# A graph layer with retrieved experts: ScalarE's exponential and gelu behind the fourth pair's scores, and the first tile's residual sum ahead of the weights' means

## The chip, the core and the metric

The program runs on one core of a Trainium2 chip. The core's engines have queues of their own and meet through semaphores: TensorE (PE in the profile; PEld are its weight loads) multiplies, VectorE (DVE) and ScalarE (ACT) work elementwise, GpSimd (POOL) does small things and issues the gathers, SyncE (SP) issues the plain transfers. The metric is the time of one execution on the device in microseconds. The median of three runs before the change is 1159.55 us.

## What is computed

The input is a set of 1250 nodes with 512 features and a list of 21,250 edges. A graph convolution and a linear attention are added to the nodes; then each node picks experts by product keys and adds their output. Cut to what matters:

```python
xn = _layernorm(x)
h = layer_norm(xn, gamma, beta)
mean = segment_sum(h[src], dst) / max(cnt, 1)              # neighbours
gnn = relu(mean @ W_l.T + b_l + h @ W_r.T) + xn
x = x + gnn + linear_attention(xn) @ proj_weight.T + proj_bias
y = _layernorm(x)
q = layernorm_per_head(y @ Wq.T + bq) * ln_g + ln_b         # 8 heads of 256
s0, s1 = q0n @ keys0n.T, q1n @ keys1n.T                     # 2 x 256 scores a head
sc0, ix0 = top_k(s0, 16); sc1, ix1 = top_k(s1, 16)
fs, pos = top_k(sc0[:, None] + sc1[None, :], 16)            # the best 16 sums
w = softmax(fs)
inner = y @ expert_down[fi].T                               # fi from ix0 + ix1
x = x + sum_k gelu(inner) * w * expert_up[fi]
```

The chosen indices are below 512, so only 512 experts are kept on the core: `inner` is a dense product with all of them, and the 16 weights of a head are spread over them with one-hot products.

## The kernel before, in words

The nodes are cut into ten tiles of 125. In a first stage each tile is normed, multiplied with the five first weights, and three bf16 planes of its rows are stored to DRAM; R, x and the queries of the attention are spilled. Then, tile by tile, the rows of a tile's neighbours are gathered from the planes, three groups of six gathers of 128 rows (`gather_first`, `gather_second`, `gather_rest` on GpSimd). There is one buffer for each of the six, and a gather waits until TensorE has used what lies in its buffer (`slots_free`). TensorE sums the rows of a group with one-hot matrices that VectorE writes (`onehots`), all three groups into one bank (`sum_first`, `sum_second`, `sum_rest`).

What goes from engine to engine for tile m: ScalarE copies the sums out (`sums_out`, into `gnn`), and waits before that for `x1_ready` of tile m − 1, as `gnn` is still read until then. VectorE divides and adds R and x (`add_neighbours`), and weighs the attention's queries (`attend`). TensorE projects them (`project`), ScalarE copies the projection out (`projection_out`), and VectorE adds it to `gnn` (`sum_up`, line 859): that is the tile's residual sum, kept in `x1`, with its mean and variance. GpSimd turns the variance into an inverse deviation (`inverse_deviation`).

Each engine's order is written out by hand: a prologue, then rounds i = 0 to 9 by `iterations`. The prologue gathers tiles 0 to 2. In it VectorE also takes the means of the expert queries' weights (`means_of_weights`, four reductions, line 875) and subtracts them (`center_weights`, two pairs of instructions, line 886). GpSimd's prologue has `inverse_deviation(m - 1)` behind `gather_rest(m)`.

In round i, n = i + 1 is the tile whose scores are made, m = i + 3 the one that is gathered (rounds 0 to 6), and p = i − 1 the one that is finished; in round 0 there is no p. The scores of a tile come in four pairs of heads, j = 0 to 3. TensorE transposes a pair's queries, ScalarE scales and shifts them (`affine(n, j)`, L558), TensorE multiplies them with the keys (L1279), ScalarE copies the scores out (`scores_out`, L568), and GpSimd squares the queries for their norms (`squares`, L411). GpSimd's `gather_rest(m)` stands behind `squares(n, 2)`. Among these ScalarE spreads codes (`spread_codes`, L584), applies gelu to the inner products of tile n (`activate`, L577) and the exponential of tile i (`exponentials`, L594). Gelu and the exponential each need their table, loaded by an `ACT_TABLE_LOAD` of the same line where the other was in use. VectorE sorts scores, waits for the exponential (`exp_out`) ahead of the softmax's sum (L982), sorts a head of the next tile, and waits for the query norms (`norms_out`, L932).

The order in ScalarE's `scores(n, cur, p, m)` from the third pair on, and that of VectorE's prologue, are what the change touches.

Of the kernel before, what the change touches and what calls it, by code (L numbers as in the profile page):

```python
# [6 lines left out]
def build(nc, x, src_cols, dst_cols, dst_rows, w_first, w_proj, w_ffn, e_up, cols_in, b_l, proj_b, bq, keys, out):  # L7
# [38 lines left out]
    with ctx:  # L46
# [431 lines left out]
        def _(act):  # L478
# [74 lines left out]
            def affine(n, j):  # L553
                act.wait_ge(tr_ps, n * 4 + (j + 1))
                act.wait_ge(s_ps, n * 8 + (2 * j + 1))
                act.wait_ge(v2_ready, n * 4 + (j + 1))
                for f in range(2):
                    last = nc.scalar.activation(  # L558
                        vT[:, f, :, :], ps[:, 2, 2 * T * f:2 * T * f + 2 * T].rearrange("p (h t) -> p h t", h=2),
                        ACT.Identity, scale=lgc[:, f:f + 1], bias=lbc[:, f:f + 1])  # L560
                last.then_inc(vT_ready, 1)

            def scores_out(n, j, cur):
                for h in (2 * j, 2 * j + 1):
                    if cur is not None:
                        act.wait_ge(topk_done, cur * 8 + (h + 1))
                    act.wait_ge(s_ps, n * 8 + (h + 2))
                    nc.scalar.activation(sc[:, h, :, :],  # L568
                                         ps[0:T, 3 + h % 2, :].rearrange("p (f e) -> p f e", f=2), ACT.Copy)\
                        .then_inc(sc_ready, 1)  # L570

            def activate(n, p):
                if p is not None:
                    act.wait_ge(G_ready, n)
                act.wait_ge(inner_ps, n + 1)
                act.sem_inc(gelu_open, 1)
                nc.scalar.activation(gelu2[:, ds(n % 2, 1), :], ps[:, 5:6, 0:4 * T], ACT.Gelu)\  # L577
                    .then_inc(gelu_ready, 1)
# [17 lines left out]
            def scores(n, cur, p, m):  # L596
                affine(n, 0)
                scores_out(n, 0, cur)
                square(n, 2)
                if p is None and cur is not None:  # L600
                    spread_codes(cur, 0)
                    spread_codes(cur, 1)
                affine(n, 1)
                normalize(n, 2)
                if p is not None:
                    finish(p)
                scores_out(n, 1, cur)
                square(n, 3)
                if p is None and cur is not None:
                    spread_codes(cur, 2)  # L610
                    spread_codes(cur, 3)
                affine(n, 2)
                normalize(n, 3)
                if p is None and cur is not None:
                    exponentials(cur)
                if p is not None:
                    for q in range(4):
                        spread_codes(cur, q)
                activate(n, p)
                scores_out(n, 2, cur)  # L620
                if p is not None:
                    exponentials(cur)
                affine(n, 3)
                scores_out(n, 3, cur)
                if m is not None:
                    sums_out(m)
                    denominators_out(m)
# [47 lines left out]
        def _(dve):  # L675
# [7 lines left out]
            def clear_steps(n):  # L683
                dve.wait_ge(dve_step, n)
                dve.sem_clear(dve_step)
# [138 lines left out]
            def onehots(m):  # L824
                first = dve.value_load(bounds[0:1, 0, ds(m, 1)], min_val=0, max_val=NC)
                groups = dve.value_load(bounds[0:1, 1, ds(m, 1)], min_val=0, max_val=GROUPS_MAX)
                before = dve.value_load(bounds[0:1, 2, ds(m, 1)], min_val=0, max_val=GROUPS_MAX * NT)
                with dve.Fori(0, groups) as n:
                    k = before + n
                    slot = k % RING  # L830
                    dve.wait_ge(slots_free, k * GC + 1)
                    nc.vector.tensor_tensor(  # L832
                        D1[:, ds(slot, 1), :, :].rearrange("p a u n -> p (a u) n"),
                        iotaN[:, ds(m * T, E)].unsqueeze(1).to_broadcast([E, GC, E]),
                        ecol[:, ds(first + n * GC, GC)].unsqueeze(2).to_broadcast([E, GC, E]), ALU.is_equal)\
                        .then_inc(onehots_ready, 1)
# [14 lines left out]
            def attend(m, need, done):  # L851
                dve.wait_ge(den_out, m + 1)
                dve.wait_ge(q_loaded, m * 16 + 16)
                k = done(nc.vector.reciprocal(den, den))
                need(k)
                nc.vector.tensor_tensor(pin, qm, den, ALU.mult).then_inc(pin_ready, 1)
# [40 lines left out]
            count = [0]  # L897

            def done(ins):
                count[0] += 1  # L900
                ins.then_inc(dve_step, 1)
                return count[0]
# [131 lines left out]
            def prologue():  # L1034
                onehots(0)
                dve.wait_ge(spilled, 48 * NT)
                done(nc.vector.tensor_copy(iotaL, iotaN[:, 0:LO].unsqueeze(2).to_broadcast([128, LO, 64])))
                for r in range(TK):
                    nc.vector.memset(place_code[:, 0, r:r + 1], float(CODE * OFF[r]))
                need(done(nc.vector.tensor_scalar(place_code[:, 1, :], iotaN[0:T, 0:TK], float(CODE), None, ALU.mult)))  # L1040
                for a in (lo16, hi16, wh16, wl16, fs_rows[96:TP, :], fi_rows[96:TP, :]):
                    last = nc.vector.memset(a, 0.0)
                last.then_inc(iotas_ready, 1)
                dve.wait_ge(iotas_ready, 1)
                onehots(1)
                add_neighbours(0, need, done)
                attend(0, need, done)
                onehots(2)
                clear_steps(count[0])
                count[0] = 0  # L1050
                means_of_weights()
                sum_up(0, need, done)
                clear_steps(count[0])
                count[0] = 0
                center_weights((0, 1))
                add_neighbours(1, need, done)
                attend(1, need, done)
                norm_x1(0, True)
                center_weights((2, 3))
                sum_up(1, need, done)  # L1060
                add_neighbours(2, need, done)
                attend(2, need, done)
                sort_scores(0, 0)
                norm_x1(1)
                for h in range(1, H):
                    sort_scores(0, h)
                norms_out(0)
                clear_steps(count[0])
                count[0] = 0
# [384 lines left out]
```

## Time and profile before

| | before |
|---|---|
| median of three runs (lowest to highest) | 1159.55 us (1157.61 to 1162.73) |
| profiled execution, its own time | 1154.73 us |
| its span, first to last instruction | 1152.9 us |
| TensorE busy | 924.3 us, 80% |
| VectorE busy | 784.5 us, 68% |
| GpSimd busy | 411.7 us, 36% |
| ScalarE busy | 310.9 us, 27% |
| TensorE's mean granted clock (1 is full speed) | 0.86 |
| the chain that ended last | PE 59%, issue 12%, DVE 10%, ACT 7%, DMA 6%, POOL 4% |

The page's shares are averages over the first stage (to about 230 us), the prologue (to about 415 us) and the rounds. To see which wait ends last in a stage one reads that stage's timeline: start of an instruction, its length, its engine and line, what it writes and reads, and in brackets how long the engine stood idle just before it and what released it.

### The profile page before, as it was taken

How to read it: one execution, taken by the hardware profiler on the slowest of the kernel's cores; microseconds unless marked ns; L12 is line 12 of the kernel's file. 1: busy time of each engine (PE TensorE's matmuls, PEld its weight loads, DVE VectorE, ACT ScalarE, POOL GpSimd, SP SyncE). 2: the span in 40 equal slices, each digit the busy share in tenths (PEclk: the TensorE clock that was granted, in tenths of full speed). 3: DMA queues.
4: the chain of work that ended last, by engine and by line, in shares of the span. 5: the costliest groups of instructions: out<-in, count | busy, mean ns of one | idle time of the engine just before them, and what ended most of it. 6: DMA issues, size and time to landing. Idle time of an engine off the chain costs nothing.

```text
span 1152.9 us, 15879 instructions
## 1 busy us (share of the span) xinstructions
PE 924.3 (80%) x4698; PEld 582.4 (51%) x4725; DVE 784.5 (68%) x2683; ACT 310.9 (27%) x631; POOL 411.7 (36%) x481
## 2 busy tenths in 40 slices
PE   3899999946617988997997979979979799694606
PEld 1556565612202645655664656556647566473404
DVE  3543343132182667698997997989979989989891
ACT  1121211100000544125143152251342523525020
POOL 3022121036355235535445265355463622312000
PEclk9999999968859998898798798987988888877656
DMA  7521111287537004332333243333223400000000
GB/s 241 153 88 59 53 67 45 76 317 223 187 112 240 31 4 133 129 100 83 109 95 104 86 146 117 106 89 109 92 82 112 147 27 10 1 10 1 10 0 9
DMA packets 29962, 109.66 MB, mean 95 GB/s; under 512 B 4003, under 2 KB 7447, under 8 KB 28479
## 3 DMA queue, kind: packets, MB, share of 16 engines
q0 software_dynamic: 14400, 70.79, 19.5%
q1 hardware_dynamic: 14539, 37.18, 9.7%
q10 hardware_dynamic: 948, 0.79, 0.3%
q8 instruction: 35, 0.57, 0.2%
q14 instruction: 40, 0.33, 0.1%
HBM read 94.65 MB, written 14.08 MB: 94 GB/s over the span
## 4 chain that ended last, share of the span: by engine, by line
PE 59%; issue 12%; DVE 10%; ACT 7%; DMA 6%; POOL 4%; POOLq 1%; SPq 0%; DVEq 0%; ACTq 0%
PE ps L1244 10%; PE ps L1339 10%; PE ps L1113 10%; PE ps L1196 6%; DMA arena<-planes,islot 5%; PE ps L1279 4%; PE ps L1224 4%; PE ps L1138 3%; ACT arena L584 3%; PE ps L1347 3%; POOL arena L375 2%; PE ps L1288 2%; DVE arena L914 1%; DVE side L913 1%; DMA arena<-in_x 1%
## 5 line engine op out<-in xcount | busy, mean ns | idle before, releaser
L375 POOL DMA_INDIRECT arena<-planes,islot x180 | 209.8, 1166 | 84.4 <-issue 50.4
L1244 PE MATMUL ps<-wbig,xnT 128*125 128x512 f32 x320 | 148.1, 606 | 4.7 <-ACT xnT L537 4.7
L1196 PE MATMUL ps<-arena 128*128 128x512 bf16 x513 | 137.8, 407 | 3.2 <-issue 1.7
L1279 PE MATMUL ps<-knT,side 128*125 128x256 f32 x320 | 91.0, 435 | 55.6 <-ACT side L558 55.6
L1339 PE MATMUL ps<-arena 128*128 128x16 f16 (+1 forms) x1260 | 118.5, 243 | 20.8 <-issue 12.8
L1339 PEld LDWEIGHTS ps<-arena 128*128 128x128 f16 x1260 | 118.2, 232 | 25.9 <-issue 17.7
L1279 PEld LDWEIGHTS ps<-knT,side 128*125 128x125 f32 x320 | 67.6, 217 | 74.7 <-ACT side L558 58.0
L1244 PEld LDWEIGHTS ps<-wbig,xnT 128*125 128x125 f32 x320 | 59.6, 192 | 74.4 <-issue 66.8
L411 POOL TENSOR_TENSOR side<-side 128x500 f32<-128x500 f32 x40 | 42.3, 1058 | 137.3 <-ACT side L558 136.7
L332 POOL TENSOR_TENSOR rs<-rs,minus_half 125x2 f32<-125x2 f32 (+1 forms) x60 | 42.8, 714 | 132.1 <-DVE rs L702 110.2
L832 DVE TENSOR_TENSOR arena<-iotaN,ecol 128x768 f16 x30 | 27.4, 959 | 76.0 <-PE ps L1196 60.2
L568 ACT ACTIVATE arena<-ps 125x512 f32<-125x512 f32 x80 | 46.7, 598 | 108.8 <-PE ps L1279 108.2
L1193 PE MATMUL ps<-onesb,arena 128*128 128x1 bf16 x180 | 31.2, 174 | 52.1 <-DMA arena<-planes,islot 50.7
L1113 PE MATMUL ps<-wbig,xnT 128*125 128x512 f32 x160 | 72.8, 599 | 0.0
L1193 PEld LDWEIGHTS ps<-onesb,arena 128*128 x180 | 18.6, 104 | 97.5 <-issue 86.4
L913 DVE FIND_INDEX8 side<-side,arena 125x8 uint32<-125x256 f32 x160 | 67.1, 420 | 0.0
L909 DVE MAX8 side<-arena 125x8 f32<-125x256 f32 x160 | 59.2, 412 | 11.2 <-ACT arena L568 10.9
L914 DVE MATCH_REPLACE8 arena<-side,arena 125x256 f32<-125x256 f32 x160 | 65.6, 410 | 0.0
L921 DVE FIND_INDEX8 side<-side,arena 125x8 uint32<-125x256 f32 x160 | 65.1, 420 | 0.0
L1196 PEld LDWEIGHTS ps<-arena 128*128 x540 | 42.0, 101 | 41.1 <-issue 11.5
L584 ACT ACTIVATE arena<-side 125x1600 int16<-125x1600 f32 x40 | 58.3, 1539 | 16.3 <-POOL side L423 16.3
L918 DVE MAX8 side<-arena 125x8 f32<-125x256 f32 x160 | 59.6, 414 | 0.0
(215 smaller groups left out, 1611.1 us busy)
## 6 DMA issues: line engine op xcount, KB each, us to landing
wbig<-in_w_first SPq DMA_DIRECT2D x5, 1024.0 KB, 14.9
wbig<-in_w_ffn SPq DMA_DIRECT2D x5, 1024.0 KB, 13.7
planes<-arena SPq DMA_DIRECT2D x10, 375.0 KB
arena<-planes,islot POOLq DMA_INDIRECT x180, 4.7
R_kept<-arena SPq DMA_DIRECT2D x10, 250.0 KB
x_kept<-arena SPq DMA_DIRECT2D x10, 250.0 KB
q_kept<-arena SPq DMA_DIRECT2D x10, 250.0 KB
arena<-q_kept SPq DMA_DIRECT2D x10, 250.0 KB, 5.1
```

What stands on the lines that cost most here:

```text
L375: nc.gpsimd.indirect_dma_start(rows[:, u, :], None, planes[:, :], bass.IndirectOffsetOnAxis(ap=islot[:, s, u:u + 1], axis=0)).then_inc(row ...
L584: nc.scalar.activation(cirep[:, a, :, :], ci[:, a, :].unsqueeze(3).to_broadcast([T, 2, C, TK]), ACT.Copy)\
L909: k = [done(nc.vector.max(v[:, 0:8], x)) for x, v, p in pairs]
L913: nc.vector.max_index(p[:, 0:8], v[:, 0:8], x)
L914: k2.append(done(nc.vector.match_replace(x, v[:, 0:8], x, LOWEST)))
L918: k.append(done(nc.vector.max(v[:, 8:16], x)))
L921: last = nc.vector.max_index(p[:, 8:16], v[:, 8:16], x)
L1113: last = nc.tensor.matmul(ps[0:T, bank, :], lhs[:, k, :], w[:, k, :], start=(k == 0), stop=(k == KC - 1))
L1196: last = nc.tensor.matmul(ps[:, 7, :], d_ap, rows[:, u, D * j:D * j + D], start=False, stop=False, skip_group_check=True)
L1244: nc.tensor.matmul(ps[0:T, j % 2, :], yT[:, k, :], WqT[:, j, k, :], start=(k == 0), stop=False)
L1279: last = nc.tensor.matmul(ps[0:T, 3 + h, NK * f:NK * f + NK], vT[:, f, h, :], knT[:, f, :], start=True, stop=True)
L1339: last = nc.tensor.matmul(ps[:, 5 + q // 32, 16 * (q % 32):16 * (q % 32) + 8 * a], Lh_flat[:, q::64], Hh[:, part, :, 0:a, q].rearrange("p ...
```

## The change

In ScalarE's `scores`, gelu (`activate`) moves from ahead of the third pair's copies to the end, and in the rounds that have a p the exponential moves from ahead of the fourth pair's `affine` to behind its copies. The fourth pair's scale and shift and its copies thereby stand directly behind the third pair's copies. In VectorE's prologue, `sum_up(0)` moves from behind `means_of_weights` to ahead of `onehots(2)`, and one clearing of the step counter goes with it.

```diff
@@ ScalarE, scores(n, cur, p, m) @@
                 if p is not None:
                     for q in range(4):
                         spread_codes(cur, q)
-                activate(n, p)
                 scores_out(n, 2, cur)
+                affine(n, 3)
+                scores_out(n, 3, cur)
                 if p is not None:
                     exponentials(cur)
-                affine(n, 3)
-                scores_out(n, 3, cur)
+                activate(n, p)
                 if m is not None:
                     sums_out(m)
                     denominators_out(m)
@@ VectorE, prologue @@
                 add_neighbours(0, need, done)
                 attend(0, need, done)
+                sum_up(0, need, done)
                 onehots(2)
                 clear_steps(count[0])
                 count[0] = 0
                 means_of_weights()
-                sum_up(0, need, done)
-                clear_steps(count[0])
-                count[0] = 0
                 center_weights((0, 1))
```

ScalarE's program in round 2, from the code spreads (L584) to the copy of the gathered sums (L522), before the change. L568 are score copies, L558 the scale and shift, L577 gelu, L594 the exponential:

```order
L584 ACTIVATE arena<-side 125x1600 x4
L577 ACT_TABLE_LOAD
L577 ACTIVATE arena<-ps 128x500
L568 ACTIVATE arena<-ps 125x512 x2
L594 ACT_TABLE_LOAD
L594 ACTIVATE arena<-arena 125x128
L558 ACTIVATE side<-ps,cols 128x250 x2
L568 ACTIVATE arena<-ps 125x512 x2
L522 ACTIVATE arena<-ps 125x512
```

The same place on ScalarE with the change:

```order
L584 ACTIVATE arena<-side 125x1600 x4
L568 ACTIVATE arena<-ps 125x512 x2
L558 ACTIVATE side<-ps,cols 128x250 x2
L568 ACTIVATE arena<-ps 125x512 x2
L594 ACT_TABLE_LOAD
L594 ACTIVATE arena<-arena 125x128
L577 ACT_TABLE_LOAD
L577 ACTIVATE arena<-ps 128x500
L522 ACTIVATE arena<-ps 125x512
```

The four instructions of the exponential and of gelu, two of them table loads, moved behind both pairs' copies, and the exponential now precedes gelu.

VectorE's program in the prologue, behind `attend(0)` (L854, L856), as a piece of the difference; L825 is the start of `onehots(2)`:

```order
 L854 RECIPROCAL arena<-arena 128x500
 L856 TENSOR_TENSOR xnT<-arena 128x500
+L862 TENSOR_TENSOR x<-arena 125x512
+L865 BN_STATS bn<-x 125x6
+L867 BN_AGGR mv<-bn 125x2
+L869 TENSOR_SCALAR x1rstd<-mv 125x1
+L870 COPY x1mean<-mv 125x1
 L825 TENSOR_LOAD bounds
 L825 ISA x2
```

The five instructions of `sum_up(0)` now stand ahead of the third tile's one-hot matrices. Further on in VectorE's prologue, between the reductions (L875) and the first pair of `center_weights` (L886):

```order
 L875 TENSOR_REDUCE wmean<-wbig 128x4x2 x4
 L879 TENSOR_SCALAR wmean<-wmean 128x32
-L685 ISA
-L862 TENSOR_TENSOR x<-arena 125x512
-L865 BN_STATS bn<-x 125x6
-L867 BN_AGGR mv<-bn 125x2
-L869 TENSOR_SCALAR x1rstd<-mv 125x1
-L870 COPY x1mean<-mv 125x1
 L685 ISA
 L886 TENSOR_TENSOR wbig<-wbig,wmean 128x2048 x2
```

They are gone from there, with one clearing (L685); the centering follows the means directly.

## Rows read from the trace of the kernel before

**Rows 1.** Timeline of TensorE in the prologue: start, length (us), instruction, [idle before].
```profile
306.22 0.81 PE L1196 MATMUL ps<-arena 128*128 128x512 bf16 x3
...
325.60 0.20 PE L1185 MATMUL ps<-zero 1*128 1x24 f16 x1 [10.62 <-ACT cnt L523]
```
**Rows 2.** Timeline of GpSimd in the prologue; L375 are the gathers' issues.
```profile
283.74 1.09 POOL L375 DMA_INDIRECT arena<-planes,islot  x1 [0.30 <-issue]
...
308.34 0.95 POOL L375 DMA_INDIRECT arena<-planes,islot  x1 [0.30 <-issue]
326.18 2.55 POOL L397 TENSOR_TENSOR x1rstd<-x1rstd,minus_half 125x1 f32<-125x1 f32 x1 [16.89 <-DVE x1mean L870]
...
331.48 1.04 POOL L375 DMA_INDIRECT arena<-planes,islot  x1 [0.94 <-POOL islot L370]
...
336.58 3.07 POOL L375 DMA_INDIRECT arena<-planes,islot  x1 [0.30 <-issue]
339.95 1.90 POOL L375 DMA_INDIRECT arena<-planes,islot  x1 [0.31 <-issue]
...
363.40 0.58 POOL L397 TENSOR_TENSOR x1rstd<-x1rstd,minus_half 125x1 f32<-125x1 f32 x1
...
365.08 1.03 POOL L375 DMA_INDIRECT arena<-planes,islot  x1 [0.95 <-PE ps L1196]
```
**Rows 3.** Timeline of VectorE in the prologue.
```profile
283.93 3.27 DVE L854 RECIPROCAL arena<-arena 128x500 f32<-128x500 f32 x1
...
314.81 8.86 DVE L875 TENSOR_REDUCE wmean<-wbig 128x8 f32<-128x2048 f32 x4
...
324.10 0.69 DVE L862 TENSOR_TENSOR x<-arena 125x512 f32<-125x512 f32 x1 [0.20 <-DVE wmean L879]
...
336.54 4.49 DVE L886 TENSOR_TENSOR wbig<-wbig,wmean 128x2048 f32<-128x2048 f32 x2
```
**Rows 4.** Timeline of ScalarE in the prologue.
```profile
305.56 0.60 ACT L533 ACTIVATE arena<-ps 125x512 f32<-125x512 f32 x1 [22.68 <-PE ps L1224]
```
**Rows 5.** Timeline of ScalarE in round 2.
```profile
606.20 1.28 ACT L577 ACT_TABLE_LOAD   x1
...
607.98 1.08 ACT L568 ACTIVATE arena<-ps 125x512 f32<-125x512 f32 x2
609.08 1.28 ACT L594 ACT_TABLE_LOAD   x1
...
610.59 0.99 ACT L558 ACTIVATE side<-ps,cols 128x250 f32<-128x250 f32 x2
```
**Rows 6.** Timeline of TensorE in rounds 1 (540) and 2.
```profile
540.17 0.17 PE L1193 MATMUL ps<-onesb,arena 128*128 128x1 bf16 x1
...
611.64 3.78 PE L1279 MATMUL ps<-knT,side 128*125 128x256 f32 x8 [6.37 <-ACT side L558]
...
618.88 0.17 PE L1193 MATMUL ps<-onesb,arena 128*128 128x1 bf16 x1
```
**Rows 7.** Timeline of GpSimd in the same rounds, each tile's last gather.
```profile
535.11 0.95 POOL L375 DMA_INDIRECT arena<-planes,islot  x1 [0.30 <-issue]
...
612.61 0.95 POOL L375 DMA_INDIRECT arena<-planes,islot  x1 [0.30 <-issue]
```
**Rows 8.** The page: a group (busy, mean ns, idle), and the gathers (us to landing).
```profile
L832 DVE TENSOR_TENSOR arena<-iotaN,ecol 128x768 f16 x30 | 27.4, 959 | 76.0 <-PE ps L1196 60.2
...
arena<-planes,islot POOLq DMA_INDIRECT x180, 4.7
```
**Rows 9.** Timeline of VectorE in round 2, and in round 7 (999).
```profile
612.64 0.28 DVE L982 TENSOR_REDUCE side<-arena 125x8 f32<-125x128 f32 x1
...
622.84 0.17 DVE L932 TENSOR_SCALAR side<-ps 125x16 f32<-125x16 f32 x1 [4.39 <-PE ps L1288]
...
999.05 0.17 DVE L932 TENSOR_SCALAR side<-ps 125x16 f32<-125x16 f32 x1
```
**Rows 10.** Busy time by stretch: stretch, us, PE, PEld, DVE, ACT, POOL, granted clock, DMA.
```profile
612.00:616.00 4.00, 3.76 (x11) 2.63 (x12) 3.86 (x12) 1.09 (x2) 2.29 (x3) 0.52 0.79 261
```

## The prediction

> **What bounds the kernel now.** I read the page first (its shares stand in the table above): TensorE is the busiest engine, VectorE next, and the chain that ended last runs mostly over TensorE, with pieces of "issue" and of waiting for gathers. That is an average over stages, so I went on to the timelines of the two places that the diff touches.
>
> The first is the prologue, where tiles 0 to 2 are gathered and summed before the rounds begin. There TensorE stands still for 10.62 us at 325.60, at the opening of tile 2's sums [rows 1], and GpSimd for 16.89 us before it may take tile 0's inverse deviation [rows 2]. Both wait for one thing. VectorE runs `sum_up(0)` only at 324.10, after the four reductions of `means_of_weights`, 8.86 us from 314.81, and those stand behind the third group of `onehots(2)` [rows 3]. ScalarE may not overwrite `gnn` with tile 1's sums before `x1_ready`, and GpSimd has no gather of tile 2 in flight, because `inverse_deviation(0)` stands ahead of `gather_first(2)` in its program. What ends the stall last is `sum_up(0)`, and its input is there early: ScalarE's `projection_out(0)` begins at 305.56 and takes 0.60 [rows 4].
>
> The second is the rounds i = 1 to 8. In round 2 TensorE waits 6.37 us for ScalarE's `affine(n, 3)` [rows 6]. On ScalarE four spreads of codes, gelu with its table, the third pair's scores, and the exponential with its table come ahead of it [rows 5].
>
> **The prologue, part 2 of the change.** `sum_up(0)` now follows `attend(0)`. It can start when `projection_out(0)` ends, 305.56 + 0.60 = 306.16. From its first instruction to GpSimd's start took 326.18 − 324.10 = 2.08 us [rows 2, 3], so GpSimd could go on at 308.24. But it is still issuing tile 1's gathers until 308.34 + 0.95 = 309.29 [rows 2]; so the wait of 16.89 us is gone and GpSimd's own queue is next. For the following tile it needs 365.08 − 363.40 = 1.68 us from the inverse deviation to the first gather [rows 2]. First gather of tile 2: 309.29 + 1.68 = 310.97 instead of 331.48, **20.5 us earlier**. Its row slot is free, as TensorE used it at 306.22 + 0.81 [rows 1]. ScalarE and TensorE are ready too: TensorE's wait began at 325.60 − 10.62 = 314.98, and the first rows land about 4.7 us after their issue [rows 8], at 315.7.
>
> What is new beside these gathers? VectorE's work. One pair of `center_weights` ran beside the gathers before: the issue at 336.58 took 3.07 and the one at 339.95 took 1.90, against 0.95 for an undisturbed one [rows 2], so a pair of 4.49 us [rows 3] costs 2.12 + 0.95 = 3.1 us, or 0.68 us per us. Now both pairs run beside gathers, since the first one follows the reductions at about 324: **−3.1 us**. The three instructions of `onehots(2)`, 0.96 each [rows 8], also read two tensors; two of them now follow `sum_up(0)` and meet the start of the gathers, the third comes near 314 as before: 3 × 0.96 × 0.68 = **−2.0 us**. The reductions, 8.86 us, fell into GpSimd's idle time, so no row shows how they get on with it. The bounds are nothing and 8.86 × 0.68 = 6.0 us. The nearest row is another instruction with one input, the reciprocal of 3.27 us from 283.93, under which an issue at 283.74 took 1.09 [rows 2, 3]; I take 0 and keep 6.0 for the range. Sum: 20.5 − 3.1 − 2.0 = **15.4 us**, between 9.4 and 20.5.
>
> The Trainium skill, "SBUF — State Buffer", section "Who interferes with whom", says that a VectorE reduction never contends with GpSimd on this chip, and that a tensor_tensor does not hold up a DMA's descriptors although it reads both operands from SBUF, which the page marks as inferred. Its first half is the value taken; by its second half both deductions would vanish and the prologue would give 20.5 us, but the issues of 3.07 and 1.90 us under `center_weights` speak against that, and the rows decide.
>
> Two things could eat the gain before the rounds. TensorE's `project(1)` needs `attend(1)`, which ends ahead of the second pair of `center_weights`, at about 336.54 − 2.08 = 334.5, as `sum_up(0)` no longer stands ahead of it; there TensorE may stop for a us or two, but the third group's gathers are then in flight, so 0. And `body(0)` needs the centered weights: they are ready by 336.54 + 4.49 = 341.03 even at their old time [rows 3], while tile 2's gathers are issued over 363.40 − 331.48 = 31.9 us [rows 2], to about 342.9. So this costs nothing. From there on it is the same chain, earlier.
>
> **The rounds, part 1.** In front of `affine(n, 3)` gelu and its table load go, 607.98 − 606.20 = 1.78 us, and the exponential and its load, 610.59 − 609.08 = 1.51 us [rows 5]: TensorE's last pair of scores would start 3.3 us earlier, at 608.35 instead of 611.64 [rows 6]. Then it needs tile m's gathered rows, and these do not come earlier, since `gather_rest` hangs on `squares(n, 2)`, ahead of all this. In round 2 the last issue is at 612.61 and TensorE's use of it at 618.88; in round 1 at 535.11 and 540.17 [rows 6, 7]. That is 6.27 and 5.06 us, the largest and the smallest of the six rounds 1 to 6. With 4.7 us to landing [rows 8] 1.6 and 0.4 us are left. I take 0.9 us a round, near the middle of these two; bounds are 0, if landings are slower there than the median, and 3.3: 6 × 0.9 = **5.4 us**.
>
> Rounds 7 and 8 have no gather but gain nothing: in round 7 VectorE comes to `norms_out` at 999.05 without any wait [rows 9], so VectorE sets the pace there. Rounds 0 and 9 have the exponential at its old place; two more table loads arise (gelu and exponential now alternate strictly), in rounds 1 and 9, 1.28 us each, behind other work: 0.
>
> Where the exponential is late: TensorE's last scores take up to 3.78 us [rows 6] and the copy behind them half of 1.08, 0.54 [rows 5]; from 608.35 that puts its end at 612.7, the exponential's at 614.2 (1.51 us more) and gelu's at 616.0 (1.78 more). VectorE wants the exponential at 612.64 [rows 9], so it stops 1.6 us. It is covered: VectorE idles 4.39 us later in the round before `norms_out` [rows 9], 3.5 with TensorE 0.9 earlier. Queued behind gelu on ScalarE is `sums_out(m)`, for which TensorE waits. Its input comes only after the last gathered block, which starts at 618.88 − 0.9 = 618.0, so gelu is covered too; if the rows came earlier than that by 2 us, it would not be.
>
> **Sum.** 15.4 + 5.4 = 20.8 us from the profiled execution's own 1154.73 us gives 1133.9. The median of the runs, 1159.55, is 4.8 above that execution, so I forecast 1138.7, rounded 1139 us, with a range of its own of 1131 to 1147.
>
> **Rivals.**
> 1. *The rows keep up.* If GpSimd's gathers also land earlier in the rounds, each of the six gives its full 3.3 us: 15.4 + 19.8 = 35.2, time 1124. For it: landings vary, and a quicker one helps. Against it: `squares(n, 2)`, which starts them, is not moved. 7%.
> 2. *The reductions hold up GpSimd* at the rate of `center_weights`, and nothing comes of the rounds: 9.4 us, time 1150. For it: no row has both at once. Against it: the reciprocal row. With part of it the time is about 1146. 13%.
> 3. *Slower: the low clock spreads.* After its 6.37 us of waiting TensorE ran eight matmuls in 3.78 us [rows 6], and the granted clock of 612 to 616 was 0.52 [rows 10], about the lower of its two levels, 1.2 GHz. Now the wait is cut in two, about 3.1 us before the scores and the rest among the gathered blocks. If that level then holds on into the next round's weights, each us at it costs half a us; from 20.8 / 6 = 3.5 us a round, that is 7 us more at the low level in each of six rounds, the whole gain is gone, and at 10 us a round it is 6 × 5 − 20.8 = 9 us slower, 1169. Against it: total idle time does not grow. 3%.
> 4. *The change doesn't do what it says*: `sum_up(0)` runs earlier, but something else keeps tile 2 back. Only the rounds' 5.4 us are left: 1154, within 0.5%. Against it: GpSimd's queue at 309.29 names what comes next. 5%.
>
> **How the numbers follow.** My forecast has 72%, the rivals 7, 13, 3 and 5. A measurement of this kernel tells about 0.5%, 5.8 us, from no change. Faster by more than that are the forecast and rivals 1 and 2: 92%. Within it: rival 4, 5%. Slower: 3%. The forecast's own range of 1131 to 1147 widened to hold most of rival 2 is 1130 to 1149; rival 1 and the last two, 15%, are left out.
>
> **What would show it.** Right: `sum_up(0)` of VectorE at about 306, the first gather of tile 2 near 311 to 313, tile 2's sums over some 15 us earlier, no wait of TensorE near 10 us between tiles 1 and 2, GpSimd's issues near 0.95 us under the reductions. In the rounds: `affine(n, 3)` directly behind the third pair's scores, TensorE's wait for it near 3 us, and new waits for gathered rows behind it; rounds of about 0.9 us less; VectorE stopping at the softmax's sum and idling less before `norms_out`. Wrong: long issues of GpSimd between 315 and 324 (rival 2), no waits for rows (rival 1), a granted clock below the present 0.86 over the span (rival 3), a wait of GpSimd between 309 and 326 (rival 4).

## The result, and the profile after

The changed kernel takes 1129.7 us (median of four runs, 1127.09 to 1130.67), beside it the kernel before 1158.58: ratio 0.975, 95% interval 0.9705 to 0.9794. That is 28.9 us less; 1139 was predicted, with a range of 1130 to 1149; the direction is as forecast, and the gain is two fifths larger than the 20.8 us of the prediction's sum. The profiled execution took 1129.19 us, its span is 1127.4 against 1152.9, 25.5 us less. Two executions that lay over 1.5% above the fastest of their kernel, one of 1550.31 us (e1) and one of 1143.38 us (e11), are left out of the medians and ratios below. The changed kernel's line numbers are two lower than before's from L1055 on (L1235 is L1233, L1279 is L1277).

The page of the changed kernel: span, busy times (us, share, instructions), the chain by engine, a group (busy, mean ns, idle before), and the gathers (us to landing):
```profile
span 1127.4 us, 15880 instructions
...
PE 933.8 (83%) x4698; PEld 582.7 (52%) x4725; DVE 777.6 (69%) x2683; ACT 313.7 (28%) x633; POOL 415.1 (37%) x481
...
PE 59%; issue 13%; DMA 9%; POOL 8%; DVE 5%; ACT 4%; POOLq 2%; SPq 0%; DVEq 0%; ACTq 0%
...
L1277 PE MATMUL ps<-knT,side 128*125 128x256 f32 x320 | 90.5, 433 | 28.9 <-ACT side L558 28.9
...
arena<-planes,islot POOLq DMA_INDIRECT x180, 4.8
```
On the chain VectorE fell from 10% to 5% and ScalarE from 7% to 4%; gathers (DMA and POOL) rose from 6% and 4% to 9% and 8%. ScalarE has two instructions more, the two table loads.

**The prologue.** TensorE's timeline, from the end of tile 1's sums (first L1233) to that of tile 2's, answering [rows 1]:
```profile
316.24 1.16 PE L1233 MATMUL ps<-arena 128*128 128x125 f32 x8
317.33 0.18 PE L1183 MATMUL ps<-zero 1*128 1x24 f16 x1
...
336.67 6.42 PE L1222 MATMUL ps<-projT,xnT 128*125 128x512 f32 x8 [0.80 <-DVE xnT L856]
...
351.81 1.16 PE L1233 MATMUL ps<-arena 128*128 128x125 f32 x8
```
The wait of 10.62 us is gone; the opening at 317.33 follows at once. Between the two L1233 lie 351.81 − 316.24 = 35.57 us. In the kernel before the same line is L1235:
```profile
313.82 1.16 PE L1235 MATMUL ps<-arena 128*128 128x125 f32 x8
...
368.18 1.16 PE L1235 MATMUL ps<-arena 128*128 128x125 f32 x8
```
That is 54.36 us. So the prologue gave **18.8 us**.

GpSimd's timeline there, answering [rows 2]:
```profile
310.34 0.95 POOL L375 DMA_INDIRECT arena<-planes,islot  x1 [0.30 <-issue]
311.31 0.59 POOL L397 TENSOR_TENSOR x1rstd<-x1rstd,minus_half 125x1 f32<-125x1 f32 x1
...
313.50 1.16 POOL L375 DMA_INDIRECT arena<-planes,islot  x1 [0.94 <-PE ps L1194]
...
319.98 0.95 POOL L375 DMA_INDIRECT arena<-planes,islot  x1 [0.30 <-issue]
...
327.10 2.46 POOL L375 DMA_INDIRECT arena<-planes,islot  x1 [0.30 <-issue]
329.87 1.90 POOL L375 DMA_INDIRECT arena<-planes,islot  x1 [0.30 <-issue]
335.04 0.19 POOL L370 COPY islot<-arena 128x6 uint32 x1 [3.27 <-DMA arena<-planes,islot]
336.18 1.29 POOL L375 DMA_INDIRECT arena<-planes,islot  x1 [0.95 <-PE ps L1194]
337.77 2.33 POOL L375 DMA_INDIRECT arena<-planes,islot  x1 [0.30 <-issue]
340.40 1.90 POOL L375 DMA_INDIRECT arena<-planes,islot  x1 [0.30 <-issue]
```
The inverse deviation (L397) follows tile 1's last issue without a wait, and tile 2's first gather is at 313.50 instead of 331.48. VectorE's timeline shows what ran beside each issue, answering [rows 3]:
```profile
308.52 0.69 DVE L862 TENSOR_TENSOR x<-arena 125x512 f32<-125x512 f32 x1 [18.97 <-ACT arena L533]
...
312.78 1.83 DVE L832 TENSOR_TENSOR arena<-iotaN,ecol 128x768 f16 x2 [2.27 <-PE ps L1194]
...
317.24 8.86 DVE L875 TENSOR_REDUCE wmean<-wbig 128x8 f32<-128x2048 f32 x4
...
326.45 4.49 DVE L886 TENSOR_TENSOR wbig<-wbig,wmean 128x2048 f32<-128x2048 f32 x2
...
336.99 4.49 DVE L886 TENSOR_TENSOR wbig<-wbig,wmean 128x2048 f32<-128x2048 f32 x2
```
Under the reductions (317.24 to 326.1) issues take 0.95 to 0.97; the slow ones, 2.46, 1.90, 2.33 and 1.90, lie beside the two pairs of L886. Each of the four begins while one subtraction runs and ends 0.82 us behind it: the first subtraction, of 2.29 us, ends at 326.45 + 2.29 = 328.74, the issue at 327.10 + 2.46 = 329.56.

**The rounds.** ScalarE's timeline in round 2, answering [rows 5]:
```profile
588.87 1.09 ACT L568 ACTIVATE arena<-ps 125x512 f32<-125x512 f32 x2
589.83 1.04 ACT L558 ACTIVATE side<-ps,cols 128x250 f32<-128x250 f32 x2
...
594.41 0.60 ACT L568 ACTIVATE arena<-ps 125x512 f32<-125x512 f32 x1 [1.11 <-PE ps L1277]
595.03 1.28 ACT L594 ACT_TABLE_LOAD   x1
596.32 0.31 ACT L594 ACTIVATE arena<-arena 125x128 f32<-125x128 f32 x1
596.65 1.28 ACT L577 ACT_TABLE_LOAD   x1
597.94 0.59 ACT L577 ACTIVATE arena<-ps 128x500 f32<-128x500 f32 x1
601.33 0.60 ACT L522 ACTIVATE arena<-ps 125x512 f32<-125x512 f32 x1 [2.80 <-PE ps L1215]
```
TensorE's of the same stretch, answering [rows 6], and then GpSimd's last issue of a gather, answering [rows 7]:
```profile
590.92 3.39 PE L1277 MATMUL ps<-knT,side 128*125 128x256 f32 x8 [2.85 <-ACT side L558]
...
597.18 0.17 PE L1191 MATMUL ps<-onesb,arena 128*128 128x1 bf16 x1 [0.57 <-DMA arena<-planes,islot]
...
598.85 0.17 PE L1191 MATMUL ps<-onesb,arena 128*128 128x1 bf16 x1 [0.82 <-DMA arena<-planes,islot]
...
600.10 0.17 PE L1191 MATMUL ps<-onesb,arena 128*128 128x1 bf16 x1 [0.41 <-DMA arena<-planes,islot]
...
600.92 0.37 PE L1215 MATMUL ps<-zero 1*128 1x512 f16 x1
```
```profile
595.47 0.95 POOL L375 DMA_INDIRECT arena<-planes,islot  x1 [0.30 <-issue]
```
The wait for `affine(n, 3)` is 2.85 us instead of 6.37, and three waits for rows have come behind it, summing to 1.8. The last block is used 600.10 − 595.47 = 4.63 us after its issue, against a median landing of 4.8, so now the rows set the end of the sums. VectorE's timeline, answering [rows 9]:
```profile
596.66 0.29 DVE L982 TENSOR_REDUCE side<-arena 125x8 f32<-125x128 f32 x1 [1.08 <-ACT arena L594]
...
604.06 0.17 DVE L932 TENSOR_SCALAR side<-ps 125x16 f32<-125x16 f32 x1 [2.75 <-PE ps L1286]
```
It stops 1.08 us for the exponential, and idles 2.75 instead of 4.39 before the norms: the stop is covered.

From the start of one round's L1339 on TensorE to that of the next, and from the last gather's issue to the closing of the sums, in us:

| round | 1 | 2 | 3 | 4 | 5 | 6 | 7 |
|---|---|---|---|---|---|---|---|
| length before | 76.55 | 78.71 | 77.55 | 75.66 | 77.94 | 75.78 | 67.03 |
| length after | 76.13 | 75.53 | 75.44 | 75.24 | 76.28 | 74.67 | 65.72 |
| issue to closing, before | 5.82 | 7.04 | 6.94 | 6.41 | 6.94 | 6.54 | |
| issue to closing, after | 5.54 | 5.41 | 5.52 | 5.48 | 5.57 | 5.64 | |

Rounds 1 to 6 gave 8.9 us, of which 6.5 in the second pair of rows; round 7 gave 1.3. With the prologue's 18.8 that is 29.0; the rest of the program is 3.5 longer in this execution (tile 1's sums end 2.4 us later, and what lies behind round 7 is 0.9 longer).

### The profile page after: what moved, and what is told of

The parts are those of the page before. It is cut to its first block, busy times and chain, and to the rows that moved or that the text cites. A ratio compares the mean times of both kernels' runs of the same rounds, so it can differ in the third digit from the quotient of the medians.

```text
span 1127.4 us, 15880 instructions
## 1 busy us (share of the span) xinstructions
PE 933.8 (83%) x4698; PEld 582.7 (52%) x4725; DVE 777.6 (69%) x2683; ACT 313.7 (28%) x633; POOL 415.1 (37%) x481
## 4 chain that ended last, share of the span: by engine, by line
PE 59%; issue 13%; DMA 9%; POOL 8%; DVE 5%; ACT 4%; POOLq 2%; SPq 0%; DVEq 0%; ACTq 0%
PE ps L1242 13%; PE ps L1337 10%; PE ps L1111 10%; DMA arena<-planes,islot 7%; POOL arena L375 5%; PE ps L1277 4%; PE ps L1222 4%; PE ps L1194 3%; PE ps L1345 3%; PE ps L1136 3%; PE ps L1286 1%; POOL side L423 1%; DMA arena<-in_x 1%; PE ps L1143 1%; PE ps L1266 1%
## 5 line engine op out<-in xcount | busy, mean ns | idle before, releaser
L375 POOL DMA_INDIRECT arena<-planes,islot x180 | 213.0, 1183 | 83.7 <-issue 49.0
L1242 PE MATMUL ps<-wbig,xnT 128*125 128x512 f32 x320 | 152.9, 622 | 5.4 <-ACT xnT L537 5.4
L1194 PE MATMUL ps<-arena 128*128 128x512 bf16 x513 | 140.3, 407 | 2.7 <-issue 1.2
L1277 PE MATMUL ps<-knT,side 128*125 128x256 f32 x320 | 90.5, 433 | 28.9 <-ACT side L558 28.9
L1277 PEld LDWEIGHTS ps<-knT,side 128*125 128x125 f32 x320 | 66.6, 214 | 47.6 <-ACT side L558 31.2
L568 ACT ACTIVATE arena<-ps 125x512 f32<-125x512 f32 x80 | 46.9, 598 | 112.9 <-PE ps L1277 112.9
L1111 PE MATMUL ps<-wbig,xnT 128*125 128x512 f32 x160 | 74.4, 610 | 0.0
L909 DVE MAX8 side<-arena 125x8 f32<-125x256 f32 x160 | 59.2, 411 | 11.2 <-ACT arena L568 10.9
L914 DVE MATCH_REPLACE8 arena<-side,arena 125x256 f32<-125x256 f32 x160 | 65.6, 410 | 0.0
L584 ACT ACTIVATE arena<-side 125x1600 int16<-125x1600 f32 x40 | 58.3, 1540 | 17.0 <-POOL side L423 17.0
L558 ACT ACTIVATE side<-ps,cols 128x250 f32<-128x250 f32 x80 | 40.5, 563 | 68.7 <-PE ps L1266 68.7
```

The source lines that it names most:

```text
L375: nc.gpsimd.indirect_dma_start(rows[:, u, :], None, planes[:, :], bass.IndirectOffsetOnAxis(ap=islot[:, s, u:u + 1], axis=0)).then_inc(row ...
L584: nc.scalar.activation(cirep[:, a, :, :], ci[:, a, :].unsqueeze(3).to_broadcast([T, 2, C, TK]), ACT.Copy)\
L909: k = [done(nc.vector.max(v[:, 0:8], x)) for x, v, p in pairs]
L914: k2.append(done(nc.vector.match_replace(x, v[:, 0:8], x, LOWEST)))
L1111: last = nc.tensor.matmul(ps[0:T, bank, :], lhs[:, k, :], w[:, k, :], start=(k == 0), stop=(k == KC - 1))
L1194: last = nc.tensor.matmul(ps[:, 7, :], d_ap, rows[:, u, D * j:D * j + D], start=False, stop=False, skip_group_check=True)
```

## The experiments

Each edit is a change to the kernel named ahead of it. Ratios are to the kernel before, run on the same chip in the same batch.

**e1 and e2: each part alone.** e1 leaves ScalarE's order as before, e2 VectorE's prologue. From the changed kernel, e1:
```diff
+                activate(n, p)
                 scores_out(n, 2, cur)
-                affine(n, 3)
-                scores_out(n, 3, cur)
                 if p is not None:
                     exponentials(cur)
-                activate(n, p)
+                affine(n, 3)
+                scores_out(n, 3, cur)
```
and e2:
```diff
-                sum_up(0, need, done)
                 onehots(2)
                 clear_steps(count[0])
                 count[0] = 0
                 means_of_weights()
+                sum_up(0, need, done)
+                clear_steps(count[0])
+                count[0] = 0
```


> Only the sum of tile 0 is moved ahead, ScalarE's order is that of before. By the prediction's prices (issues beside two-input work of VectorE cost 5.1 us) 15.4 us less than before, about 0.987 of it; by the sizes in the changed kernel's trace 18.8 us less, about 0.984. From the denominators of tile 1 to those of tile 2 (line 1235 of before) 54.4 us in before and 35.6 in the changed kernel: here 35 to 36 by the trace, 39 by the prediction. Rounds as in before, 76 to 79 us.

> Only ScalarE's order in the rounds is changed. By the prediction 5.4 us less than before (0.995), by the sizes in the changed kernel's trace 9 to 10 us less (0.992). Rounds 1 to 6 sum to 463 us in before (76.7, 78.7, 77.4, 75.7, 77.9, 75.8) and 453 in the changed kernel. In each of them TensorE's end of the sums comes 5.4 to 5.6 us after the last gather's issue, if the gathered rows are what is waited for; 5.8 to 7.0 as in before, if not. The prologue as in before.

e1: 1137.13 us in the median of five, ratio 0.9857 (0.9812 to 0.9902), by the ratio 16.5 us less; tile 1's to tile 2's sums 35.94 us, rounds 1 to 6 together 460.7, as before. e2: 1145.3 us in the median of eleven, ratio 0.9906 (0.9878 to 0.9934), 10.9 us less; tile 1's to tile 2's sums 54.35, as before; rounds 1 to 6 of 76.06, 75.59, 75.52, 75.06, 75.26 and 79.37 us, the issue to closing 5.26 to 5.82. Behind the sums of the long round the granted clock is 0.50, in the five others 1.00. e2's interval excludes the prediction's 0.995; e1's holds both of its expectations, and its 35.94 us agree with the one from the trace. The two parts add up to 27.4 of the 28.9 us, within intervals of 5 and 3 us to either side: as far as that tells, they act apart, and by the traces each does so in its own place.

**e3: the kernel before again**, as it was, to see how far two profiles of one kernel differ.

> The kernel before, once more, for what a single profiled execution says of the median. If the 4.8 us between the first profiled execution and the median were an accident of that execution, this one lies anywhere between 1153 and 1163 us and the stages differ from the first trace by such amounts; if the profile itself makes the execution shorter, this one also lies some 4 us below the median of its runs.

Ratio 0.9999 (0.9965 to 1.0032). Profile: 1151.96 us, tile 1's to tile 2's sums 54.06 (54.36 in the first), rounds 1 to 6 together 460.4 (462.2). Differences of 2 us in the rounds are thus no effect of an edit. This profiled execution again lies below the median of its runs, by 3.9 us (1155.84), as the second expectation had it; but in other kernels it lies between 3.5 below (e10) and 1.7 above (e4, e7), so the two are not told apart.

**e4: the gathers earlier.** The changed kernel; GpSimd loads the three values that `gather_rest` needs ahead of `squares(n, 2)` instead of behind it:
```diff
-            def gather_rest(m):
-                first, groups, before = bounds_of(m)
+            def gather_rest(m, loaded=None):
+                first, groups, before = loaded or bounds_of(m)
...
+                if m is not None:
+                    loaded = bounds_of(m)
...
-                    gather_rest(m)
+                    gather_rest(m, loaded)
```


> The changed kernel, and GpSimd reads the three bounds of gather_rest ahead of squares(n, 2), in time in which it waits for ScalarE's affine(n, 2), instead of behind it. If the landing of the last gathered rows ends the wait in rounds 1 to 6 (theory), each round is shorter by the 1.0 to 1.5 us that the three loads take there, 6 to 9 us less than the changed kernel, about 1122. If ScalarE's or TensorE's own chain ends it (rival), no difference: 1129 to 1130.

1128.23 us, ratio 0.9754 (0.9709 to 0.9798): no difference from the changed kernel's 0.975, which is the rival's time. The last gathers are 1.1 to 2.7 us earlier in their rounds, and the sums close with them, 62.2 us into a round in the mean instead of 63.4; so the rows do set that end. But only rounds 2 and 4 keep it (73.5 us); the others take 76.6 to 79.2. Busy time by stretch in this kernel, behind the sums in round 1 and at the same place in round 2, columns as in [rows 10]; and TensorE's next weights in the two rounds (from L463 on e4's numbers, and from there on those of e8 and e11, are at least two above the changed kernel's):
```profile
522.00:526.00 4.00, 3.74 (x13) 2.69 (x13) 1.47 (x8) 0.81 (x3) 2.80 (x1) 0.50 0.00 0
598.00:602.00 4.00, 3.54 (x13) 1.79 (x12) 2.87 (x9) 0.76 (x2) 3.80 (x2) 1.00 0.00 0
```
```profile
524.52 4.97 PE L1244 MATMUL ps<-wbig,xnT 128*125 128x512 f32 x8 [0.26 <-ACT xnT L539]
...
599.07 3.70 PE L1244 MATMUL ps<-wbig,xnT 128*125 128x512 f32 x8 [0.46 <-ACT xnT L539]
```
In round 1 the granted clock is at 0.50 behind the sums, in round 2 at 1.00. The products with the next tile's first weights (L1244) then take 4.97 us instead of 3.70 and begin 6 us behind the sums instead of 4.3. In all four long rounds the clock from the sums to these products is 0.51 to 0.63, in both short ones 1.00. That is the mechanism of the prediction's third rival, in small: it takes back what the rows gave.

**e5: gelu alone behind the copies.** The changed kernel with the exponential ahead of `affine(n, 3)` again:
```diff
                 scores_out(n, 2, cur)
-                affine(n, 3)
-                scores_out(n, 3, cur)
                 if p is not None:
                     exponentials(cur)
+                affine(n, 3)
+                scores_out(n, 3, cur)
                 activate(n, p)
```


> The changed kernel, but the exponential goes back ahead of the fourth pair's scale and shift; only gelu stays behind the copies. Theory (in the changed kernel the landing of the gathered rows sets the end of the sums in rounds 1 to 6, so half the way is enough): the last sums still end about 5.5 us behind the last gather's issue, TensorE's scores of the last pair start about 1.5 us later than in the changed kernel, and the rounds are as long within 0.5 us each; time within 3 us of the changed kernel's 1129.7 (1128 to 1133). Rival (what ScalarE does ahead of the last scores sets the pace, each us counts): only 1.78 of the 3.3 us a round are moved, so rounds 1 to 6 give about half of their 9 us; time about 1134 to 1135, the sums ending about 6.2 us behind the last issue.

1130.99 us, ratio 0.9777 (0.9727 to 0.9827). The last scores start 1.7 us later in a round than in the changed kernel, and the issue to closing is 5.31 to 6.07 us, 5.7 in the mean, against 5.5. By this distance gelu's 1.78 us bring nearly all, and the exponential's 1.51 only some 0.2 us a round: the slack behind the scores is nearly used up, as the first theory has it. Rounds 1 to 6 sum to 457.0 us, just above the changed order's (450.9 to 456.9). The time speaks for the theory too, but its interval does not exclude the rival's 1134.

**e6: no centering.** The changed kernel; the queries' weights stay uncentered, everything else is done:
```diff
-                    last = nc.vector.tensor_tensor(
-                        w, w, wmean[:, :, 2 * j:2 * j + 2].unsqueeze(3).to_broadcast([128, KC, 2, QD]), ALU.subtract)
-                last.then_inc(Wq_centered, 1)
+                dve.sem_inc(Wq_centered, 1)
```


> The changed kernel without the two pairs of subtractions of the centering (L886), so the expert queries' weights are not centered; everything else is done. It prices VectorE's two-input work beside the gathers of tile 2. The prediction's rate (0.68 us per us of such work, 3.1 us a pair): from the first gather of tile 2 to its last denominators 38.3 us in the changed kernel falls by about 6 to 32. Theory from the two traces (a slow issue is mostly lost in waits for buffers that follow anyway): it falls by 1.6 to 3 us, to 35 to 36.5. If nothing was lost at all: 38.

From tile 2's first gather to its denominators 346.01 − 311.71 = 34.30 us, against 351.81 − 313.50 = 38.31 in the changed kernel (38.19 in e5): 4.0 us for two pairs, **2.0 a pair**, between the two expectations: neither the rate of 3.1 a pair nor an issue mostly lost in later waits. The time is 1125.46 us (two runs), ratio 0.9726 (0.9666 to 0.9786). GpSimd's timeline of e6, at the places of the slow issues:
```profile
325.90 1.32 POOL L375 DMA_INDIRECT arena<-planes,islot  x1 [0.30 <-issue]
327.52 0.95 POOL L375 DMA_INDIRECT arena<-planes,islot  x1 [0.30 <-issue]
332.42 0.19 POOL L370 COPY islot<-arena 128x6 uint32 x1 [3.94 <-DMA arena<-planes,islot]
```
Without the pairs the issues from there on take 0.95 to 1.34. GpSimd's wait for a landed group is 3.94 instead of 3.27: 0.7 us of the slower issues had been hidden in that wait.

**e7: the residual sum one step later**, behind `onehots(2)` and still ahead of the means:
```diff
-                sum_up(0, need, done)
                 onehots(2)
+                sum_up(0, need, done)
```


> The changed kernel with the first tile's residual sum one step later, behind the third tile's one-hot matrices and still ahead of the weights' means. Theory (VectorE's residual sum is what lets GpSimd go on, us for us): the sum starts at about 317 instead of 308.5, GpSimd's inverse deviation at about 319.5 instead of 311.3, the first gather of tile 2 about 8 us later, and the time about 7 to 8 us above the changed kernel's: 1136 to 1138. Rival (another thing, such as TensorE's or the buffers, sets the start of tile 2's sums, and the place ahead of the matrices is worth nothing): GpSimd starts later but the sums of tile 2 end within 2 us of the changed kernel's, time 1129 to 1132.

1140.18 us, ratio 0.9846 (0.9798 to 0.9895). VectorE's sum starts at 315.55, and GpSimd's timeline has its wait again:
```profile
308.99 0.95 POOL L375 DMA_INDIRECT arena<-planes,islot  x1 [0.30 <-issue]
317.62 0.57 POOL L397 TENSOR_TENSOR x1rstd<-x1rstd,minus_half 125x1 f32<-125x1 f32 x1 [7.68 <-DVE x1mean L870]
...
320.51 1.04 POOL L375 DMA_INDIRECT arena<-planes,islot  x1 [0.94 <-POOL islot L370]
```
The mechanism is shown: GpSimd waits 7.68 us for VectorE, and the tiles' sums lie 9.5 us further apart (45.11 against 35.57). The time is 10.5 us above the changed kernel's, more than the 7 to 8 expected.

**e8 and e11: work for TensorE in its wait.** e4 with twelve matmuls of zeros ahead of the last scores, e8 with one row, e11 with 128; they add nothing to the result:
```diff
                 transpose_queries(n, 3)
+                if m is not None:
+                    for _ in range(12):
+                        nc.tensor.matmul(ps[:, 7, :], zero16[0:1, 0:E], zero16[0:1, :], start=False, stop=False,
+                                         skip_group_check=True)
                 scores(n, 3)
```


> The kernel with GpSimd's early loads (e4) and, in rounds 0 to 6, twelve matmuls of zeros on TensorE in its wait between the last pair's transposes and its scores; they add nothing to the result. Theory (what took e4's gain back is TensorE's clock, which falls after this wait): the granted clock of the last scores is 1.00 instead of 0.5, these scores take about 1.9 instead of 3.7 us, the next round's first weights 3.7 instead of 5 to 6, rounds about 73.5 us each as e4's rounds 2 and 4; time 1114 to 1120. Rival (the clock falls in spite of it, or the matmuls stand in the way): rounds 75.5 to 78, time 1126 to 1132.

> As e8, but the twelve matmuls of zeros take 128 rows instead of one (a larger tile of zeros). Theory (the work of TensorE ahead of the last scores decides their clock, and one row of zeros is little work): the last scores take about 1.9 us instead of 2.9 to 3.8, the next round's first weights 3.7 instead of 4.8 to 5.0 in all rounds, rounds near 73.5 us each, time 1114 to 1119. Rival (what lowers the clock lies further back, or such work does not raise it): the scores stay at 2.9 to 3.8 us, and the time within 4 us of e8's 1124.7.

TensorE's timeline in round 1 of e8, and then of e11:
```profile
505.90 2.76 PE L1328 MATMUL ps<-zero 1*128 1x512 f16 x12
508.82 3.68 PE L1279 MATMUL ps<-knT,side 128*125 128x256 f32 x8 [0.16 <-ACT side L560]
```
```profile
509.79 2.75 PE L1328 MATMUL ps<-zero 128*128 128x512 f16 x12
512.80 1.99 PE L1279 MATMUL ps<-knT,side 128*125 128x256 f32 x8 [0.25 <-ACT side L560]
...
518.94 0.17 PE L1193 MATMUL ps<-onesb,arena 128*128 128x1 bf16 x1 [1.20 <-DMA arena<-planes,islot]
...
528.30 4.98 PE L1244 MATMUL ps<-wbig,xnT 128*125 128x512 f32 x8 [0.26 <-ACT xnT L539]
```
e8: 1124.66 us (1119.47 to 1128.51), ratio 0.9721 (0.9678 to 0.9763). Its scores stay slow, so its theory fell, and yet its rounds are 75.1 us in the mean, e4's 76.4. Its interval overlaps the changed kernel's; that it beats it is not shown. e11: its scores do run at full speed (1.99 us in each of the six rounds), and it gains nothing: 1133.63 us (1126.13 to 1140.10), ratio 0.9794 (0.9739 to 0.9849). Behind its scores TensorE waits for rows (1.20 us), and the products with the next weights take 4.63 to 6.07 us instead of 3.70 in five of the six rounds, which range from 73.1 to 78.5 us. e4, without zeros, has 4.97 us at the same place in round 1, so it is not shown that the zeros put the low clock there. Both expectations missed a side: the clock of the scores can be bought, and it is not what the round is made of.

**e9 and e10: the changed kernel and e1 again**, for the scatter of executions.

> The changed kernel once more, beside the next one. Open is why the 4.8 us by which the median lay above the profiled execution of before did not carry over. Theory (the old order on ScalarE leaves TensorE's clock lower in part of the executions, and the new one does not): its executions lie within about 5 us of one another, with granted clocks of 0.863 to 0.871, median within 1.5 us of 1129.7, and no more than 3 us above the fastest. Rival (the offset is an accident of which execution was profiled, and every order scatters alike): they scatter over 8 us or more, as the kernel before does (14 us).

> Only the residual sum is moved, ScalarE keeps its old order. Theory as for the run before this one: it scatters like the kernel before, over 8 us or more, with granted clocks of 0.850 to 0.863 and a median 3 us or more above its fastest execution; median about 1139. Rival: it scatters as the changed kernel does.

e9: 1128.22 us, ratio 0.9759 (0.9719 to 0.9799); five of its six executions lie at 1126.5 to 1129.3 with granted clocks of 0.869 to 0.874, the sixth at 1136.1 with 0.862. e10: 1139.84, ratio 0.9857 (0.9816 to 0.9898); 1135.6 to 1145.5 at 0.859 to 0.868. e10 scatters over 10 us, as its theory said. e9 does so over about 3, one execution aside, but with that one over 9.65, which is the rival's side; and other kernels with the new order scatter over 6.2 us (e2) and 11.2 (e4). That the order on ScalarE sets the scatter is therefore not shown.

## Why the prediction was wrong, point by point

Most of what it said would happen did, at the places it named, but the cost of VectorE's work beside the gathers was wrong in its mechanism, and two further sizes were off to the same side. Of the 9.0 us between 1138.7 and 1129.7, 4.7 are the larger gain of the profiled execution (25.5 instead of 20.8) and 4.3 the last line of the table.

| term | predicted | measured |
|---|---|---|
| tile 2's first gather, against the end of tile 1's sums | 20.5 | 20.4 (17.66 behind it, then 2.74 ahead) |
| VectorE's two-input work beside the gathers | −5.1 | −1.6 |
| rounds 1 to 6 | 5.4 | 8.9; 7.8 over four profiles each |
| round 7 | 0 | 1.3; 0.3 over four profiles each |
| the rest of the program | 0 | −3.5 |
| profiled time to median | +4.8 | +0.5 |

- **The failed step: "costs 2.12 + 0.95 = 3.1 us, or 0.68 us per us".** The prediction priced VectorE's two-input work by a rate. The traces show a wait for the rest of one instruction: in the changed kernel's, 20 gather issues begin under an instruction of lines 832 to 886 that reads two tensors, of which 18 end 0.81 to 0.92 us behind it, and the two that begin within 0.04 us of its start take 0.95 as if alone. So an issue is held up by what is left of the instruction that it meets, less some 0.13 us. For the pairs that was 1.51 + 0.95 and 1.38 + 0.95 us, where 3.1 was taken for each, and e6 puts the two together at 4.0, as GpSimd's wait for landed rows takes up 0.7. For the matrices of `onehots(2)` it was 0.21 us instead of 2.0: one issue met the last 0.25 us of the first matrix and took 1.16, the one at 316.22 began ahead of the third, at 316.36, and took 0.95. That is where they happened to meet: in e6 an issue begins under the third matrix and takes 1.68. From tile 2's first gather to its denominators it is 38.31 us instead of 36.70 in all: −1.6 where the sum had −5.1.
- **The Trainium skill**, "SBUF — State Buffer", "Who interferes with whom": that a reduction never contends with GpSimd agrees (issues of 0.95 us under the four reductions, so rival 2 is out). That a tensor_tensor, though it contends with GpSimd's reads, does not hold up descriptors (a reason that the page calls inferred) disagrees: 2.46 us beside L886, 0.95 to 1.32 at that place without it. The prologue's 18.8 us lie between the 15.4 by the rows and the 20.5 by that sentence.
- **The step "I take 0.9 us a round".** The mechanism was right: a wait for `affine` of about 3 us (2.85), new waits for rows, an end set by the landing. The size was low for two reasons. It stood on the largest and the smallest of six rounds; the mean of the six in that trace is 5.84 us from issue to use, 1.1 above the landing's 4.7. And that trace has the shortest of four: from issue to closing, rounds 1 to 6 sum to 39.7, 42.1, 41.0 and 40.3 us in the four profiles with the old order on ScalarE (before, e3, e1, e10) and to 33.2, 32.8, 32.7 and 32.1 with the new one (after, e2, e7, e9). The means are 40.8 and 32.7, 8.1 us or 1.3 a round. The rounds themselves sum to 462.2, 460.4, 460.7 and 464.5 us and to 453.3, 456.9, 455.6 and 450.9: means 461.9 and 454.2, 7.8 us less. So in the mean this distance accounts for the whole gain of these rounds.
- **Round 7: the 0 stands.** It is 1.3 us shorter in this pair of profiles, but 67.0, 65.6, 65.6 and 66.9 us in the four with the old order and 65.7, 65.6, 66.4 and 66.1 in the four with the new: 0.3 apart in the mean, less than they scatter. VectorE has no wait at L982 or at the norms in it, before and after, as forecast.
- **The step "The median of the runs, 1159.55, is 4.8 above that execution"**, carried over as a constant. Before's executions scatter from 1149.2 to 1163.6 us, and over 56 of them the longer ones have the lower granted clock (0.857 in the mean of the 18 below 1153.3 us, 0.852 of the 25 above 1158); both profiled ones were short. Of the changed kernel's ten, nine lie within 4.2 us, at 0.865 to 0.874, both profiled ones among them. The clock rises with either part: in one batch before has 0.852 in the mean, e10, which has only the residual sum moved, 0.863 and the changed kernel (e9) 0.870; in another before has 0.854 and e2, with ScalarE's new order alone, 0.864. How the parts bring it about, and whether the gap belongs to the old kernel or to those two executions, stays open.
- **Right**, with their numbers: the wait of GpSimd gone and its queue next (311.31 behind the issue of 310.34); `project(1)` stopping a us or two (0.80); the centered weights in time (341.5, last issue 345.57); the table loads hidden (313.7 us of ScalarE instead of 310.9); VectorE's stop covered; gelu covered (ended at 598.53, `sums_out` waits 2.80 us more).
- **Rivals.** 1, the rows keep up: no, landing is 4.8 us in the median and the last rows are waited for in all six rounds. 3, the low clock: not over the span here (0.868), but e4, e11 and one round of e2 show it at work. 4: out by 18.8 us. With the two measured sizes (−1.6 and 7.8) the sum is 26.7, and from a median of before of 1157 to 1159 that is 1130 to 1132.

## What to carry to other kernels

Price an instruction that another engine holds up by what is left of the other's instruction when the two meet, and not by a rate; then see whether a wait further on hides a part of it. Where a change shortens a wait in front of a landing, read the distance from issue to use in every round, and in a second profile, and not in the extremes of one. And do not add the gap between one profiled execution and the median to another kernel's forecast without a second profile: look first at how far the executions scatter, and with what clock.

## What was not expected of the hardware

A gather's issue on GpSimd that begins under a two-input instruction of VectorE waits that instruction out: 18 of 20 such issues in the changed kernel (lines 832 to 886) end 0.81 to 0.92 us behind it, whatever its length (0.68 to 2.29 us), while issues under the four one-input reductions take 0.95 to 0.97.

TensorE's low clock was taken from one place and stood at another. In e11 the scores behind the wait took 1.99 us in every round, in e8 2.86 to 3.78; yet e11's median is 1133.63 us and e8's 1124.66, and the products with the next weights, 3.70 us at full clock, took 4.6 to 6.1 in five of e11's six rounds, in three of e8's and in four of e4's. In e4 rounds of one kernel with the same program fell into two lengths, 73.5 and 76.6 to 79.2 us, by whether the clock behind the sums was 1.00 or 0.51 to 0.63.
